# Held tiles of the adjacency matrix loaded from ScalarE's queue, not SyncE's

## The edit

The issue of the 45 held loads moves from SyncE's program to ScalarE's. In turn 0 ScalarE issues them after it has copied the combined weights; in every later turn at the head of its own program for that turn, behind the copy of the previous state, each after the due product that frees its buffer. Buffers, sizes and waits of the loads stay as they are.

```diff
--- before.py
+++ after.py
@@ -268,12 +268,6 @@
                         load_x(n + 1)
                     if t == 0 and n == 0:
                         sp.dma_start(cst[:, :], consts).then_inc(consts_in, 16)
-                for j in held(t):
-                    s = hold_slot(t, j)
-                    before = t - (j - t + 1)
-                    if before >= 0:
-                        sp.wait_ge(tile_done, number[2, before, t - 1])
-                    sp.dma_start(hold[:, s], adj[t, j]).then_inc(hold_in[s], 16)
             for kind, i, j in TURN[NB]:
                 load_passing(2, i, j)
             for k, row in enumerate((NB - HOLD - 2, NB - HOLD - 1)):
@@ -543,6 +537,14 @@
                 act.wait_ge(shared_ready, t)
                 act.activation(shared[HI, :], shared[LO, :], ACT.Copy).then_inc(shared_moved, 1)
 
+            def load_held(t):
+                for j in held(t):
+                    s = hold_slot(t, j)
+                    before = t - (j - t + 1)
+                    if before >= 0:
+                        act.wait_ge(tile_done, number[2, before, t - 1])
+                    act.dma_start(hold[:, s], adj[t, j]).then_inc(hold_in[s], 16)
+
             act.wait_ge(eps_set, 1)
             kept = 0
             for k, (b0, b1) in enumerate(PIECES + [PIECES[-1]]):
@@ -556,6 +558,7 @@
                 if k == 1:
                     act.wait_ge(w_multiplied, 2)
                     act.activation(cst[HI, 0:384], iz[0][HI, 0:384], ACT.Copy).then_inc(w_kept, 1)
+                    load_held(0)
                 if k >= 1:
                     for _ in range(*PIECES[k - 1]):
                         keep_h0(kept)
@@ -564,6 +567,8 @@
             act.wait_ge(bias_ready, 1)
 
             for t in range(NB):
+                if t >= 1:
+                    load_held(t)
                 cat_state(t, t)
                 if t >= 1:
                     move_joint(t)
```

## The computation

```python
def _ggc(x, adj, W, wih, whh, bih, bhh):
    m = adj @ (x @ W)
    gi = m @ wih.T + bih
    gh = x @ whh.T + bhh
    i_r, i_z, i_n = jnp.split(gi, 3, axis=-1)
    h_r, h_z, h_n = jnp.split(gh, 3, axis=-1)
    r = jax.nn.sigmoid(i_r + h_r)
    z = jax.nn.sigmoid(i_z + h_z)
    n = jnp.tanh(i_n + r * h_n)
    return (1.0 - z) * n + z * x
...
h = jnp.maximum(_layernorm(x, axis=-1), 0.0)
h1 = relu(_ggc(h, adj, W1, ...))
out = x + relu(_ggc(h1, adj, W2, ...))
```

## Baseline

| what | value |
|---|---|
| median of 3 runs | 968.44 us (968.39 to 968.97) |
| profiled execution, its own time | 967.18 us |
| its span | 965.1 us |
| TensorE matmul busy | 923.9 us (96%) |
| VectorE busy | 606.8 us (63%) |
| GpSimd busy | 352.5 us (37%) |
| ScalarE busy | 110.2 us (11%) |
| DMA | 371.64 MB, mean 385 GB/s, highest slices 421 GB/s |
| ring loads | 302 of 1024 KB, 10.2 us median from issue to landing |
| held loads | 45 of 1024 KB, 13.1 us median from issue to landing |
| TensorE's mean granted clock | 0.996 of full speed |

### One profiled run, no edit

The page is one execution under the profiler, slowest core; times in us unless marked ns, Lnnn a source line. Parts: engine busy times, 40 slices in busy tenths (PEclk is TensorE's granted clock), DMA queues, the critical chain, the costliest instruction groups (busy, mean ns, idle before and its releaser), DMA issues.

```text
span 965.1 us, 14663 instructions
## 1 busy us (share of the span) xinstructions
PE 923.9 (96%) x5876; PEld 411.1 (43%) x5876; DVE 606.8 (63%) x939; ACT 110.2 (11%) x238; POOL 352.5 (37%) x497
## 2 busy tenths in 40 slices
PE   5899999999999999999999999999999999999996
PEld 1233334344353535353544535445354453553332
DVE  5311324255273738394866949769598795985887
ACT  3220101010101010101000010000100001002553
POOL 1210100114141517172543916539255492671100
PEclk9999999999999999999999999999999999999998
DMA  9999999999999999999999999999999899999992
GB/s 362 421 421 421 421 421 421 421 421 420 421 421 419 415 401 408 396 401 379 390 392 358 421 368 369 391 369 407 359 380 387 346 387 324 352 344 422 372 376 76
DMA packets 53636, 371.64 MB, mean 385 GB/s; under 512 B 5952, under 2 KB 8128, under 8 KB 8896
## 3 DMA queue, kind: packets, MB, share of 16 engines
q1 hardware_dynamic: 53568, 370.70, 95.7%
HBM read 368.58 MB, written 2.10 MB: 384 GB/s over the span
## 4 chain that ended last, share of the span: by engine, by line
PE 62%; POOL 26%; DMA 8%; issue 2%; DVE 1%; SPq 0%; POOLq 0%; ACT 0%; DVEq 0%
PE late L353 24%; PE up L353 20%; PE low L381 9%; DMA ring<-adj_tiles 8%; POOL terms L318 7%; POOL terms L316 7%; POOL terms L315 7%; POOL terms L320 5%; PE late L404 4%; PE hr_ps L430 1%; PE hr_ps L427 1%; PE iz_ps L427 1%; PE up L427 1%; PE hr_ps L448 0%; PE up L430 0%
## 5 line engine op out<-in xcount | busy, mean ns | idle before, releaser
L381 PE MATMUL low<-sums,terms 128*64 128x256 f32 x864 | 203.4, 379 | 0.0
L615 DVE TENSOR_TENSOR acc<-late,acc 128x512 f32<-128x512 f32 x136 | 93.8, 690 | 169.9 <-PE late L353 120.8
L353 PE MATMUL up<-ring,y 128*64 128x512 f32 x728 | 169.6, 603 | 16.0 <-DVE y L706 8.1
L381 PE MATMUL low<-ring,terms 128*64 128x256 f32 x864 | 160.8, 387 | 12.0 <-POOL terms L320 12.0
L353 PE MATMUL late<-ring,y 128*64 128x512 f32 x728 | 165.2, 596 | 0.0
L315 POOL TENSOR_TENSOR terms<-y 128x128 f32<-128x128 f32 x108 | 80.9, 749 | 175.5 <-PE low L381 172.6
L381 PEld LDWEIGHTS low<-sums,terms 128*64 128x64 f32 x864 | 118.4, 137 | 31.2
L324 POOL TENSOR_SCALAR hs<-mix_first 128x256 f32<-128x256 f32 x16 | 13.5, 844 | 303.1 <-DVE mix_first L722 303.1
L381 PEld LDWEIGHTS low<-ring,terms 128*64 128x64 f32 x864 | 83.9, 136 | 78.3 <-POOL terms L320 41.6
L381 PE MATMUL low<-ring,y 128*64 128x256 f32 x864 | 111.6, 379 | 0.0
L381 PE MATMUL low<-sums,y 128*64 128x256 f32 x432 | 110.9, 379 | 0.0
(11 more groups left out here) (107 smaller groups left out, 686.5 us busy)
## 6 DMA issues: line engine op xcount, KB each, us to landing
ring<-adj_tiles SPq DMA_DIRECT2D x302, 1024.0 KB, 10.2
hold<-adj_tiles SPq DMA_DIRECT2D x45, 1024.0 KB, 13.1
hold<-x_feat SPq DMA_DIRECT2D x2, 1024.0 KB, 10.1
out_feat<-hold SPq DMA_DIRECT2D x16, 128.0 KB, 5.8
hs<-x_tok SPq DMA_DIRECT2D x3, 384.0 KB, 14.3
cst<-consts SPq DMA_DIRECT2D x1, 518.0 KB, 6.8
hs<-x_tok SPq DMA_DIRECT2D x1, 512.0 KB, 11.8
hs<-x_tok SPq DMA_DIRECT2D x1, 256.0 KB, 5.8
```

Of the source, the lines that this page charges most:

```text
L353: last = pe.matmul(acc[half, :], st[:, c, cols], tile[:, c, :], start=first and c < 2, stop=True, skip_group_check=True)
L381: return pe.matmul(low[bank][half, part], st, moving, start=first, stop=True, skip_group_check=True)
L615: dve.tensor_tensor(acc2[:, row, :], late[g % 2][:, :], acc2[:, row, :], ALU.add).then_inc(late_added, 1)
```

## Expected

The prediction took the loads to bound the kernel until about 119 us and TensorE after that. It added 3.6 us, beside a turn 2 stall of about 4 us, to 968.4 us: 972.0 us, range 967.5 to 976.5.

## On the chip

Run time stayed within half a per cent, up by 0.43%.

With the held loads in ScalarE's queue the kernel takes 971.94 us (median of 6; 968.37 before in the same measurement): 1.0043 times as long, 95% interval 1.0030 to 1.0056, so 3.6 us slower. The profiled execution took 971.63 us, its span grew from 965.1 to 969.7 us. Matmul busy time rose from 923.9 to 926.9 us; the bytes and the instructions are the same.

What follows compares the result with a forecast made beforehand.

Steps and rivals of the forecast that it cites:

- The sum: Whole kernel: 968.4 us before the change plus 3.6 us gives 972.0 us.
- tight tile: Turn 2: fifth ring tile after the one taken at 119.0 us, wanted at 134.95, slack 3.5 us, landing near 138.9.
- Bound by the loads first, by TensorE later: Whole kernel: loads bound it until about 119 us, then TensorE; from there a TensorE stall goes to the end.
- It is the order, not the second queue: While DMA engines are full, the change only reorders: three held tiles, 7.5 us, get ahead of ring tiles needed sooner.
- Turn 2 is the tight place, a stall of about 4 us: Turn 2: 7.5 us of held tiles against a slack of 3.5 us stall TensorE for about 4 us.
- Most of turn 0's delay is caught up before 119 us: Turn 0: ring tiles pushed back up to 7.5 us, mostly caught up in two loading-bound stretches before 119 us.
- The stalls don't add up: Turn 3: nearly the same lead as turn 2, but TensorE is already later, so its stall isn't added.
- The rival, that the due products give the early loads free time: Due products take no ring tile for 3.6 us or more; up to 2 us saved, near 966.5 us; over 0.2% faster: 0.12.

## Afterwards

### Why the prediction of 972.0 us held, and where its steps were off

**Main cause, as measured.** While the DMA engines are full (421 GB/s before and after), an earlier issue of three held tiles only moves them ahead of ring tiles that TensorE needs sooner. In turn 2 a ring tile landed 7.7 us later (151.49 us against 143.80), about the 7.5 us that three tiles take at 2.49 us each; TensorE stalled, and the lag stayed to the end. With only the three held loads of turn 2 moved, the kernel took 972.69 us (1.0053 times the kernel before, 1.0040 to 1.0067) and TensorE was 4.85 us late at the end of turn 2 and 4.90 us at the end of turn 15; with all 45 moved it took 971.94 us (1.0030 to 1.0056) and was 4.82 and 4.83 us late. (The lags are differences between two traced executions, the times are medians.)

**The sum came within 0.1 us, and that is partly luck.** The prediction worked out a stall of about 4 us in turn 2 and added 3.6 us, without a word on the difference. The six runs after the change lie between 971.53 and 973.97 us. Its tight tile was not the one that set the lag, and what it had too small in turns 0 and 1 left no mark on the total only because turn 2's lag is the larger one.

**Bound by the loads first, by TensorE later: right.** In the stretch from 100 to 150 us the DMA engines moved 421 GB/s before and after, and in all six runs with parts of the change a lag, once there at the end of turn 2 or 3, changed by less than 0.5 us until the end of turn 15. The second queue brought no bandwidth. By the Trainium skill's page "DMA: Bandwidth & Descriptors", section "Issuing engines are not separate DMA queues", loads started by different engines run on the same 16 DMA engines and interleave, and a second issuer saves issue time only; the 421 GB/s of both kernels agree.

**It is the order, not the second queue: right, and shown for turn 0.** With all loads in SyncE's one queue, and only the three held loads of turn 0 put ahead of the eighth ring load, turn 0 ended 6.47 us late, against 6.54 us when the same loads went through ScalarE. For turn 2 this was not run with one queue; there the 7.7 us, close to the time of three tiles, speak for the order.

**Turn 2 is the tight place, a stall of about 4 us: right in kind, a little small, at another tile, and not to be seen in the trace of the whole change.** The prediction counted the ring tiles behind one that TensorE had just taken at 119.0 us; it took the fifth as the critical one (slack 3.5 us) and had it stall TensorE for about 4 us. With turn 2 alone moved, TensorE took that tile only 1.6 us later than before. The one that set the lag was the tenth by the same count: VectorE must first form sums of the quarters of that tile, which TensorE then multiplies. Before the change it landed at 143.80 us and its last sum ended 2.6 us later, at 146.4 us; TensorE needed that sum at about 149.4 us, a slack of 3.0 us. It landed 7.7 us later, which leaves 4.7 us; 4.85 us were measured with turn 2 alone. In the trace of the whole change TensorE doesn't wait in turn 2 for any of those ring tiles, because turns 0 and 1 had already made it 4.6 us late; VectorE does, for 4.0 us.

**Most of turn 0's delay is caught up before 119 us: too hopeful.** With only turn 0's held loads moved, turn 0 ended 6.54 us late, 3.4 us were made up, and 3.14 us remained at the end of turn 2; the kernel took 970.2 us (1.0015 to 1.0035). There was little idle time in which to make it up: of TensorE's 7.8 us of waits for ring tiles before the change, 5.5 us lay before 55 us, in turn 0 itself, and from 55 to 119 us its matmuls stood idle for 2.2 us in all.

**Turn 1 was left out.** With turn 0's loads put back on SyncE and all others on ScalarE, TensorE waited 3.12 us for a ring tile in turn 1, ran the next two tiles 1.7 us slower (8.80 against 7.13 us), and turn 1 ended 5.84 us late; 4.86 us were left at the end of turn 2. What turn 1 alone would cost was not run: in that kernel the held loads of turn 2 were early too, and these suffice for such a lag alone.

**The stalls don't add up: right.** Turn 0 alone left 3.1 us, turn 2 alone 4.85, turns 3 to 15 alone about 2.9 in turn 3. All turns together left 4.82 us, which is the largest and not the sum. A turn that finds TensorE already late has that much more time for its loads: the tile that set turn 2's lag landed at 151.5 us with all loads moved as with turn 2 alone, so it held TensorE to the same lag, whether TensorE was already late or not. This is also why putting turn 0 back, the place of the only large wait after the change, healed nothing: 972.91 us.

**The rival, that the due products give the early loads free time: not seen.** It would have needed DMA engines with time to spare while no ring buffer comes free; they were full in turn 2 (421 GB/s) before and after. Early waits did shrink after the change, but only behind a larger loss: of a lag of 6.96 us at the end of turn 0, 2.1 us were given back by the end of turn 2.

### What to carry to other kernels

Where the DMA engines are full, a second issuing queue is a change of order: write down which tiles it moves ahead of which, and compare that time with the slack of the tile that is awaited first, which may be one that another engine prepares. A trace need not show every place that costs: an early stall hides those behind it. Undo one place, and do one place alone, before naming it the cause; here the largest of such lags counted, not their sum. In such a stretch a load belongs in the queue at the place at which its tile is used; issuing it as soon as its buffer is free is right only if nothing that is needed sooner waits behind it.

### What was not expected of the hardware

Two queues with full work shared the DMA engines evenly: with all held loads in ScalarE's queue and those of turn 0 issued near 28 us, ring tiles came 4.98 and 4.97 us apart while the held tiles were loading, where one tile alone takes 2.49 us. The Trainium skill's page "DMA: Bandwidth & Descriptors", section "Queues, rings and completion order", has each DMA engine go round-robin between the queues that have work; this agrees.

The long waits of this case cost TensorE twice. After the wait of 6.13 us in turn 0 of the changed kernel its granted clock from 29.90 to 33.60 us was 0.50, the lower of its two levels (1.2 GHz), and a tile took 3.68 us where one took 1.94 us before. The row of the windows view after the change:

```profile
29.90:33.60 3.70, 3.67 (x9) 0.92 (x9) 0.00 (x0) 0.00 (x0) 0.00 (x0) 0.50 1.03 429
```

With turn 0's loads put back on SyncE it was 0.66 from 84 to 88 us, behind the wait of 3.12 us in turn 1, and 0.50 in the second half of that stretch:

```profile
84.00:88.00 4.00, 3.67 (x6) 1.67 (x7) 0.00 (x0) 0.00 (x0) 0.00 (x0) 0.66 1.00 418
```

With turn 0's held loads issued near 28 us, two waits of 2.67 and 1.81 us lay close behind one another, and it was 0.50 from 41 to 47 us. Waits of 1.44 and 1.29 us, with turn 2 alone moved, left the granted clock of their stretch at 1.00.
